# A message-passing network on one core: where the node statistics of the last stage are taken, and the size of its tiles

## The diff under test

VectorE takes mean and variance of the nodes inside the second edge stage: each block of edges also loads 512 nodes of `x1` into one of four buffers, takes four `bn_stats` and four `bn_aggr`, and copies eight values per partition into a table (with the next block). Before the last stage ScalarE turns the whole table of variances into 1/sqrt by Ln and Exp, and VectorE makes the biases; GpSimd does nothing in the last stage. The last stage has 49 tiles of 1,024 nodes; six of eight strips are normalised by ScalarE, two by VectorE, without relu; relu is applied by ScalarE in the copy out of PSUM. The loops of the last stage on VectorE and ScalarE are unrolled.

```diff
-NT = 7
+NT = 8
+        ON_ACT = 6
 # SyncE, second stage
+            def node_load(b, q):
+                taken, = counts(sp, J * (b - 3))
+                if is_past(b, 4):
+                    sp.wait_ge(node_part, taken)
+                sp.dma_start(node_x[:, q], x1[bass.ds(b * (P * J) - P * J * (q % 2), P * NT), :].rearrange(
+                    "(p k) d -> p k d", k=NT)[:, J * (q % 2):J * (q % 2 + 1), :]).then_inc(node_arrived[q], 16)
 # GpSimd
-            node_scales(third)
 # VectorE, second stage
+            def node_stats(b, q):
+                come, here = counts(dve, b * 4 + 16 - 4 * (q % 4), J * (b + 1))
+                dve.wait_ge(const_pool, CONSTS)
+                dve.wait_ge(node_arrived[q % 4], come)
+                for j in range(J):
+                    nc.vector.bn_stats(node_parts[:, j, :], node_x[:, q % 4, j, :]).then_inc(node_part, 1)
+                dve.wait_ge(const_pool, CONSTS)
+                dve.wait_ge(node_part, here)
+                if is_past(b, 2):
+                    dve.wait_ge(node_kept, b - 1)
+                for j in range(J):
+                    nc.vector.bn_aggr(node_mv[:, q % 2, j, :], node_parts[:, j, :]).then_inc(node_moments, 1)
+
+            def node_keep(b, q):
+                dve.wait_ge(node_moments, J * (b + 1))
+                nc.vector.tensor_copy(node_table[:, bass.ds(b, 1)].rearrange("p b j s -> p (b j s)"),
+                                      node_mv[:, q % 2].rearrange("p j s -> p (j s)")).then_inc(node_kept, 1)
+
             def rel_body(b, q):
                 u = q % 2
                 if exists(b):
                     rel_mask(b, u, 0)
+                if exists(b - 1):
+                    node_keep(b - 1, q + 3)
...
                 if exists(b):
                     rel_add_up(b, u, 2)
+                if exists(b):
+                    node_stats(b, q)
                 if exists(b + 1):
                     rel_repeats(b + 1, 1 - u)
 # VectorE, last stage
+            dve.wait_ge(node_kept, NB)
+            dve.wait_ge(node_scale, 1)
+            nc.vector.scalar_tensor_tensor(node_nbias[:], node_table[:, :, :, 0].rearrange("p b j -> p (b j)"), -1.0,
+                                           node_rstd[:], ALU.mult, ALU.mult).then_inc(node_bias, 1)
+
+            def normalise(n, u):
+                dve.wait_ge(rows_in[u], 16 * (n // 8 + 1))
+                if n >= 2:
+                    dve.wait_ge(nT_psum, n - 1)
+                for k in range(ON_ACT, NT):
+                    last = nc.vector.tensor_scalar(l_h[n % 2][:, k, :], n_x[u][:, k, :],
+                                                   node_table[:, 2 * n + k // J, k % J, 0:1],
+                                                   node_rstd[:, NT * n + k:NT * n + k + 1],
+                                                   ALU.subtract, ALU.mult)
+                last.then_inc(h_part, 1)
...
-            def last_body(n, u):
-                node_body(third, n, u)
-                if exists(n - 4, NN):
-                    finish(n - 4, (u + 4) % 8)
+            for n in range(NN + 4):
+                if n < NN:
+                    normalise(n, n % 8)
+                if n >= 4:
+                    finish(n - 4, (n - 4) % 8)
 # ScalarE, last stage
+            act.wait_ge(node_kept, NB)
+            nc.scalar.activation(node_logs[:], node_table[:, :, :, 1].rearrange("p b j -> p (b j)"), ACT.Ln,
+                                 bias=eps_col[:]).then_inc(node_log, 1)
+            act.wait_ge(node_log, 1)
+            nc.scalar.activation(node_rstd[:], node_logs[:], ACT.Exp, scale=-0.5).then_inc(node_scale, 1)
...
-                    nc.scalar.copy(n_T[v][:, 0:NT * P], n_T_ps(v)).then_inc(nT_ready, 1)
+                nc.scalar.activation(n_T[n % 2][:, 0:NT * P], n_T_ps(n % 2), ACT.Relu).then_inc(nT_ready, 1)
+                for k in range(ON_ACT):
+                    last = nc.scalar.activation(l_h[n % 2][:, k, :], n_x[u][:, k, :], ACT.Identity,
+                                                scale=node_rstd[:, NT * n + k:NT * n + k + 1],
+                                                bias=node_nbias[:, NT * n + k:NT * n + k + 1])
+                last.then_inc(h_ready, 1)
```

More of the change, by code:

```diff
@@ L96, in build @@
         part_f = sb("part_f", [P, 1])
-        minus_half = sb("minus_half", [P, 2 * NT])
+        node_x = sb("node_x", [P, 4, J, D])
+        node_parts = sb("node_parts", [P, J, 6])
+        node_mv = sb("node_mv", [P, 2, J, 2])
+        node_table = sb("node_table", [P, NB, J, 2])
+        node_logs = sb("node_logs", [P, NB * J])
+        node_rstd = sb("node_rstd", [P, NB * J])
+        node_nbias = sb("node_nbias", [P, NB * J])
         zeros = sb("zeros", [P, D])
@@ L258, in build @@
         added = sem("added")
[L261 to L270, removed]
+        node_arrived = [sem(f"node_arrived{u}") for u in range(4)]
+        node_part = sem("node_part")
+        node_moments = sem("node_moments")
+        node_kept = sem("node_kept")
+        node_log = sem("node_log")
+        node_scale = sem("node_scale")
+        node_bias = sem("node_bias")
+        rows_in = [sem(f"rows_in{u}") for u in range(8)]
+        h_part = sem("h_part")
+        h_ready = sem("h_ready")
         keys_loaded = sem("keys_loaded")
@@ L314, in build @@
         added2 = sem("added2")
-        third = NodeSems("third")
         nT_psum = sem("nT_psum")
@@ L351, in build @@
         TAIL = (N - (NN - 1) * P * NT) // NT
-        TAIL_ROWS = N - (NN - 1) * P * NT - TAIL * NT
         LOADS = 12
@@ L359, in build @@
         PREP_STEPS = 35
-        CONSTS = 8
+        CONSTS = 7
         ROUNDS = (NB - AHEAD) // AHEAD * AHEAD
@@ L424, in last_store @@
                         "(p k) d -> p k d", k=NT), l_sum[u][0:TAIL]).then_inc(out_stored[u], 16)
-                    sp.dma_start(out[N - TAIL_ROWS:N, :].rearrange(
-                        "(p k) d -> p k d", p=1), l_sum[u][TAIL:TAIL + 1, 0:TAIL_ROWS]).then_inc(out_stored[u], 16)
                 else:
@@ L434, in last_body @@
                     sp.wait_ge(out_ready, free)
-                    sp.dma_start(n_x[u], node_rows(x1, n)).then_inc(third.loaded[u], 16)
+                    sp.dma_start(n_x[u], node_rows(x1, n)).then_inc(rows_in[u], 16)
                 if exists(n - 3, NN):
@@ L445, in _ @@
             for n in range(8):
-                sp.dma_start(n_x[n], node_rows(x1, n)).then_inc(third.loaded[n], 16)
+                sp.dma_start(n_x[n], node_rows(x1, n)).then_inc(rows_in[n], 16)
+            def node_load(b, q):
[4 more added lines that the diff above has]
+                    "(p k) d -> p k d", k=NT)[:, J * (q % 2):J * (q % 2 + 1), :]).then_inc(node_arrived[q], 16)
+            for b in range(4):
+                node_load(b, b)
+            with sp.Fori(4, NB - 5, 4) as b:
+                for q in range(4):
+                    node_load(b + q, q)
+            for b in range(NB - 2, NB):
+                node_load(b, b % 4)
             sp.wait_ge(added2, 16 * J * NB)
@@ L449, in _ @@
                 last_body(n, n)
-            with sp.Fori(8, NN - 15, 8) as n:
+            with sp.Fori(8, NN - 8, 8) as n:
                 for u in range(8):
                     last_body(n + u, u)
-            for n in range(NN - 8, NN + 5):
+            for n in range(NN - 1, NN + 5):
                 last_body(n, n % 8)
             for u in range(4):
-                sp.wait_ge(out_stored[u], 16 * (NN // 4) + (16 if u == (NN - 1) % 4 else 0))
+                sp.wait_ge(out_stored[u], 16 * len(range(u, NN, 4)))
         @block.gpsimd
@@ L466, in _ @@
             nc.gpsimd.iota(part_no[:], [[0, 1]], base=0, channel_multiplier=1).then_inc(const_pool, 1)
-            nc.gpsimd.memset(minus_half[:], -0.5).then_inc(const_pool, 1)
             nc.gpsimd.iota(head_no[:], [[1, 4], [0, P]], base=0, channel_multiplier=0).then_inc(const_pool, 1)
             pool.wait_ge(const_pool, CONSTS)
[L472 to L485, removed]
             pool.wait_ge(pads_ready, 1)
@@ L610, in _ @@
                                     head_no[0:BR], ALU.is_equal).then_inc(const_ready, 1)
[L613 to L649, removed]
             PER = 16 * 2 * J // AHEAD
@@ L1008, in _ @@
                 rel_body(b, b % SETS)
+            dve.wait_ge(node_kept, NB)
[12 more added lines that the diff above has]
+                last.then_inc(h_part, 1)
             def finish(n, u):
                 r = l_sum[u % 4]
-                dve.wait_ge(pair_in[u % 4], n * 4 + 16 - 4 * (u % 4))
+                dve.wait_ge(pair_in[u % 4], 16 * (n // 4 + 1))
                 dve.wait_ge(nself_psum, n + 1)
@@ L1052, in _ @@
             act.dma_start(bv_cols[:], bvC).then_inc(loaded, 16)
[L1054 to L1060, removed]
             def tile_sums(b, u):
@@ L1266, in _, with turned, normalise @@
                 rel_body(b, b % SETS)
-            def last_body(n, u):
-                v = u % 2
-                if exists(n - 2, NN):
```

(33 more changed lines are left out.)

## What the kernel has to compute

```python
h = jnp.maximum(_layernorm(x, axis=-1), 0.0)
x = x + _L0_gnn_ref(h, edge_index_t, edge_type_3, ...)      # attention by edge, summed by source: gives x1
h = jnp.maximum(_layernorm(x, axis=-1), 0.0)
x = x + _L1_gnn_ref(h, ...)                                 # second edge stage and last stage

def _L1_gnn_ref(x, weight, self_loop_weight, bias, edge_index, edge_type, num_entities):
    hr = jnp.einsum('nd,rdo->rno', x, weight)
    msg = hr[edge_type, src]
    agg = jax.ops.segment_sum(msg, dst, num_segments=num_entities)
    out = agg + x @ self_loop_weight + bias
    return jax.nn.relu(out)
```

## Baseline

| | us |
|---|---|
| median of 3 runs | 3493.55 |
| lowest and highest | 3488.05, 3497.69 |
| time of the profiled execution | 3495.38 |
| its span in the profile | 3493.5 |

### One profiled run, no edit

One profiled execution on the slowest core, in us unless ns is written; L12 is line 12 of the kernel. 1 busy time (PEld: TensorE's weight loads), 2 busy tenths in 40 slices (PEclk: granted clock), 3 DMA queues, 4 the chain that ended last, 5 costly groups with the idle time before them and its releaser, 6 DMA issues. The chain is left out here.

```text
span 3493.5 us, 112179 instructions
## 1 busy us (share of the span) xinstructions
PE 2824.0 (81%) x41360; PEld 2036.2 (58%) x41360; DVE 2902.3 (83%) x7825; ACT 2680.0 (77%) x6427; POOL 2580.5 (74%) x2030
## 2 busy tenths in 40 slices
PE   3799989888988888888886687787777787776766
PEld 2677777777777777777775344344434444343665
DVE  5688888888888888888874688888888888886998
ACT  3688888888888888888884577777777777775776
POOL 7777777777777777777773678888888888886332
PEclk9899999999999999999997899999999999998788
DMA  7644444444444444444443333333333333333787
GB/s 262 182 85 84 84 85 85 86 86 83 85 84 84 84 84 85 83 82 85 82 81 53 76 41 41 41 41 41 40 41 41 41 41 40 41 41 44 261 296 269
DMA packets 356660, 311.77 MB, mean 89 GB/s; under 512 B 61884, under 2 KB 315601, under 8 KB 355896
## 3 DMA queue, kind: packets, MB, share of 16 engines
q0 software_dynamic: 150528, 128.58, 26.2%
q1 hardware_dynamic: 203054, 180.37, 17.1%
q10 hardware_dynamic: 2954, 1.61, 0.2%
HBM read 156.06 MB, written 128.47 MB: 81 GB/s over the span
## 5 line engine op out<-in xcount | busy, mean ns | idle before, releaser
L499 POOL DMA_INDIRECT hg<-in_x,gather_idx x784 | 816.9, 1042 | 238.9 <-issue 237.0
L1492 PE MATMUL psum<-w_rel,hTs 128*128 128x512 f32 x784 | 408.4, 646 | 143.4 <-DVE own_sc L952 106.9
L532 POOL DMA_INDIRECT hg<-x,g_idx x392 | 391.5, 999 | 129.7 <-issue 129.7
L1492 PE MATMUL psum<-w_rel,hTd 128*128 128x512 f32 x784 | 393.1, 625 | 111.2 <-DVE own_sc L952 84.6
L1132 ACT COPY k_blk<-psum 32x1024 f32<-32x1024 f32 x392 | 393.5, 1004 | 42.5 <-PE psum L1326 34.9
L1119 ACT COPY a_blk<-a_turned 32x1024 f32<-32x1024 f32 x392 | 408.9, 1043 | 9.5
L515 POOL DMA_INDIRECT x<-summed,s_rows x196 | 324.6, 1656 | 104.8 <-issue 51.9
L515 POOL DMA_INDIRECT x<-summed_b,s_rows x196 | 324.3, 1655 | 102.4 <-issue 47.9
L549 POOL DMA_INDIRECT agg<-summed,s_idx x196 | 315.6, 1610 | 77.9 <-issue 56.5
L549 POOL DMA_INDIRECT agg<-summed_b,s_idx_b x196 | 315.0, 1607 | 70.8 <-issue 59.4
L1492 PEld LDWEIGHTS psum<-w_rel,hTs 128*128 128x128 f32 x784 | 139.9, 198 | 332.3 <-DVE own_sc L952 147.2
(11 more groups left out here) (203 smaller groups left out, 7993.8 us busy)
## 6 DMA issues: line engine op xcount, KB each, us to landing
m_dense<-m_strip SPq DMA_DIRECT2D x1568, 32.0 KB
agg<-b_self SPq DMA_DIRECT2D x98, 256.0 KB
x<-in_x SPq DMA_DIRECT2D x20, 1250.0 KB
hg<-in_x,gather_idx POOLq DMA_INDIRECT x784
k_blk<-x SPq DMA_DIRECT2D x28, 448.0 KB, 3.7
a_blk<-x SPq DMA_DIRECT2D x28, 448.0 KB, 3.9
hg<-x,g_idx POOLq DMA_INDIRECT x392, 2.6
own_sc<-agg SPq DMA_DIRECT2D x14, 448.0 KB, 4.6
```

The source lines that it names most:

```text
L499: nc.gpsimd.indirect_dma_start(hg[:, 2 * J * v + s, :], None, x, bass.IndirectOffsetOnAxis(ap=gather_idx[:, b, s:s + 1], axis=0)).then_inc ...
L532: nc.gpsimd.indirect_dma_start(hg[:, J * q + j, :], None, x1, bass.IndirectOffsetOnAxis(ap=g_idx[:, J * q + j:J * q + j + 1], axis=0)).the ...
L1492: last = nc.tensor.matmul(y[:, 512 * a:512 * (a + 1)], r_T[u][:, P * j:P * (j + 1)], w_rel[:, 4 * a:4 * (a + 1), :].rearrange("p r o -> p ...
```

## Timing with the edit

New time over old: 1.005, so close to no change.

The changed kernel took 3511.54 us (median of 6 runs, 3506.62 to 3516.62), the kernel before 3493.67 us (6 runs): a ratio of 1.005, 95% interval 1.0038 to 1.0063. It is 18 us slower. The forecast was 3486 us with "faster" as the likeliest side.

A forecast was written before the change was run, and what follows sets the result against it. VectorE just above GpSimd was to bound the second edge stage, DMA the last. +29 and -34 us, with some 3 us lost and regained, sum to -5; a possible last-stage gain up to 45 put it at 3486 us, range 3450 to 3525.

The forecast's parts named there:

- faster: Whole kernel: the changed kernel beats the one before, chance 0.43; within 0.3% 0.25, slower 0.32.
- What bounds the second edge stage: Second edge stage: GpSimd's four gathers and four scatters fill a 12.9 us block; VectorE is next, idle 1.3 us a block.
- The work added to VectorE: Second edge stage: four `bn_stats`, four `bn_aggr`, a copy and gaps add about 1.6 us to each block.
- The price of it: Second edge stage: VectorE becomes the limit just above GpSimd; mutual waits cost 0.3 us a block, 98 blocks, +29 us.
- The strongest way to slower: Second edge stage: each block's 256 KB load delays gathers and scatters, +0.7 us a block (+69 us); 3528 us in all.
- The last stage: Last stage: DMA replaces VectorE as limit, 73 MB at 343 GB/s, 95% used; about 233 us instead of 267, -34 us.

## Review

### Why the prediction was wrong

**What bounds the second edge stage.** The forecast took GpSimd as the limit, with a block of 12.9 us, and VectorE as next, with 1.3 to 1.45 us of idle time a block. For the kernel before the runs bear this out: with the new last stage but neither loads nor statistics the block took 12.92 us, and slow products of TensorE changed nothing in it.

**The work added to VectorE.** Forecast 1.6 us a block, measured (25.9 + 11.4 + 5.2)/30 = 1.4 us. Right.

**The price of it: the step that failed.** The forecast took VectorE's idle time to swallow 1.3 to 1.45 of the 1.6 us, VectorE then to be the limit, and added a lump of 0.3 us a block, 29 us in all, for two full engines that wait for each other. Measured were 0.6 us a block (12.90 to 13.49) and 59 us for the stage in the profiles; the statistics alone, without their loads, cost 51 us against a kernel with neither. The term was half of what it had to be, and with -34 us for the last stage this turned the forecast -5 into +18. Its reason was wrong as well. Neither engine became full: VectorE was busy for 93% of the 400 us looked at inside the stage and idle for 0.9 us a block. And where TensorE's clock stayed up, the coupling cost next to nothing: in the 48 of 85 blocks with a third product of 2.0 us GpSimd's first scatter was 0.03 us late and the block took 12.93 us. The lateness lay in the 37 blocks with a slow product. The sum had no term for TensorE's clock.

**The main cause.** The loss of the second stage goes through TensorE, whose clock the forecast left out: a later mask from VectorE and a product at half clock come together, and only together they make GpSimd late. The statistics stand on VectorE ahead of the comparison of keys and of the first mask of the next block. TensorE waits for that mask ahead of its third product, on average 2.4 us instead of 2.0, in some blocks 3.3 to 3.9. In 30 of 85 blocks the granted clock had fallen and the product took over 2.6 us, up to 3.78 where 1.98 is the time at the full clock; in seven more it took 2.5. Those 30 blocks took 14.29 us, the others 13.06. In 12 blocks the idle time was as long, 3.30 us, and the product ran at the full clock: they took 12.91 us, and their scatters were on time. Before the change 22 of 89 blocks had such a product and took 12.97 us, since ScalarE mostly came to the copy of the sums after the sums were ready (its copy ended on average 2.2 us behind them, where 0.7 is the least), which hid the delay; with the change it was 1.6 us. The longer idle time and the longer product together use up that slack (6.7 us from the end of the second product to that of the third, where up to about 5.5 did no harm): ScalarE waits for the sums, GpSimd's first scatter starts late (0.60 us a block on average), its gathers are late, and VectorE waits for their rows (0.63 us a block) although it has more work than before. Three added matmuls in TensorE's idle time of each block, with no change on VectorE, raised the granted clock of the stage from 0.92 to 0.97 and brought the kernel from 1.005 (1.0038 to 1.0063) to 0.9926 (0.9907 to 0.9945) of the kernel before, which is about 43 us (35 to 51 by the intervals, taken on two chips). The same matmuls in the kernel before made no gain (1.0014, 1.0002 to 1.0027), with the clock at 1.00.

The Trainium skill, "TensorE: Matmul & The Clock Gate", section "HAM oscillation — how this bites in real kernels", tells of a loop in which a DMA wait between two bursts of matmuls lets the clock fall to half, so that each next burst starts slow. The trace agrees on the fall and the slow start: behind 3.32 us of idle time the product took 3.78 us at a granted clock of 0.50, the level of 1.2 GHz, against 1.98 us at 2.4 GHz. Here the wait is for VectorE's mask and not for a DMA, and the clock did not fall each time: behind 44 waits of 2.9 us or more, 12 products ran at the full clock.

**What VectorE's amount of work costs by itself.** Next to nothing. With the three matmuls in the gap the stage still took 1319.7 us against 1300.1 with neither loads nor statistics, but these 20 us are again slow products: 18 blocks had one of 2.5 us or more and were 1.0 us late each, and the 70 others took 12.91 us with all of the statistics in them. No run kept the clock up in every block of the changed kernel; that such a kernel would lose nothing in this stage is worked out from these blocks, not measured.

**The strongest way to slower, as forecast, was the wrong one.** It was that the 256 KB load of each block delays gathers and scatters, for 69 us. With the loads alone the stage took 1301.3 us against 1300.1 with neither, and the whole kernel 0.9902 of the kernel before (0.9872 to 0.9932) against 0.9878 (0.9851 to 0.9905), a difference that the noise covers.

**The last stage.** Forecast: DMA becomes the limit, -34 us. Measured: 239.7 us instead of 270.5, -31 us, DMA at 321 GB/s and 0.90 of its time, VectorE and ScalarE waiting for tiles of `x1`. Right in the mechanism, with 0.90 in the place of 0.95. The size is known less well: the old last stage took 280.6 us in another profile, the new one 239 to 245, and the new last stage without loads and statistics brought the whole kernel down by 43 us (33 to 52).

**What stays open.** Moving the statistics between VectorE's first and second mask lowered the time to 0.9981 of the kernel before (0.9965 to 0.9997), though as many products were slow (31 of 87) and TensorE's mean idle time stayed at 2.37 us, which had been expected to fall. Ahead of the slow products it fell from 3.29 to 2.95 us, and their blocks took 13.81 us instead of 14.29. That fits the account, but it was read from the trace behind the run and not forecast. Why the clock falls behind one idle time of 3.3 us and not behind the next is not known. Nor is it why the first edge stage, which no run changed, ended anywhere between 1913 and 1927 us, or why the old last stage took 270.5 us in one profile and 280.6 in another.

### What to carry to other kernels

Idle time of an engine is room for work only where nobody waits for what comes behind that work in its order: ask which engine will idle longer, and whether TensorE is that engine, since its next instructions may then run at half the clock. A stage in which the limit is one engine's own order hides such slow products, so they are seen in the trace before (a 3.54 us product among those of 1.98) but cost nothing until the slack ahead of the limit is spent. So before an off-path engine is filled, find the path from it to the limit and ask how much later each result on it may come. Here about 5.5 us between the ends of two products did no harm; a late mask alone made 5.3, a slow product alone 5.75 in the kernel before, where its blocks were 0.1 us late, and both together 6.7, and 1.4 us late.

### What the runs showed of the hardware that was not expected

Adding work made a kernel faster: 768 columns of matmul a block, 1.46 us on TensorE, took about 43 us off. The granted clock of the second stage was 0.96 before, 0.92 with the statistics, 0.97 with the statistics and the matmuls, and 1.00 with the matmuls alone. The slow products came after idle times of 1.9 to 3.9 us, but not after each of them: after 3.32 us one took 3.78 us at a granted clock of 0.50, and another, after the same 3.32 us, 1.98 us at 1.00.

An extra 20 GB/s of loads beside indirect gathers and scatters (61 GB/s in all) hardly touched them: 1.2 us over a stage of 1300 in the profiles, and no difference clear of noise in the times.
